# A graph network on one core: the lookup of target ids split between two phases

## The edit

The first 30 rounds of the lookup stay in the second phase, in a function of their own that is declared after `load_weights` (before, the lookup was a part of `index_edges`, which is declared ahead of it). The other 19 rounds run in the first layer, one for each of the first 19 groups: `pick` ahead of a group's normalisation, `choose` between the additions of the group before it. VectorE's program of the first layer is unrolled (`every_turn` for `turns`), and the copy of the ids to integers goes to that phase's end. The tables that both places need are allocated for both phases.

```diff
+FOUND_EARLY = 30
+class Targets:            # look_up (TensorE), pick, choose, finish (VectorE)
+    def look_up(self, pe):
+        for n, r in enumerate(self.rounds):
+            if n >= 2:
+                pe.wait_ge(self.s_picks, n - 1)
+            for k in range(FOUND_TILES):
+                last = spread_line(matmul, self.spread[n % 2][:, k * P:(k + 1) * P], m, m.edge_low, m.ident_half, r * FOUND_TILES + k)
+            last.then_inc(self.s_low, 1)
+            if n >= 1:
+                look(n - 1)
+        look(len(self.rounds) - 1)
+    def pick(self, dve, n):
+        if n < len(self.rounds):
+            dve.wait_ge(self.s_low, n + 1)
+            self.nc.vector.tensor_scalar(self.picks[n % 2][:, :], self.spread[n % 2], self.m.number[:, 0:1], None,
+                                         ALU.is_equal).then_inc(self.s_picks, 1)
+    def choose(self, dve, n, k):
+        ...
+        self.nc.vector.scalar_tensor_tensor(self.chosen[k][:, :], self.m.numbers[:, :], self.m.edge_high[:, t:t + 1], self.candidates[j % 2][:, 0:T],
+                                            ALU.is_equal, ALU.mult, accum_out=self.m.found[:, t:t + 1]).then_inc(self.s_found, 1)
 def index_edges(...):
-        for r in range(FOUND_ROUNDS):      # VectorE: pick, choose; TensorE: look_up
-            ...
-        steps.link(v.tensor_copy(m.dst_idx[BY_SRC][:, :], found[:, :]))
+def find_targets(nc, m, ctx, block, s_parts, tiles):
+    targets = Targets(nc, m, ctx, range(0, FOUND_EARLY), "early_", [tiles[:, i, :] for i in (0, 1)])
+    @block.tensor
+    def _(pe):
+        pe.wait_ge(s_parts, 1)
+        targets.look_up(pe)
+    @block.vector
+    def _(dve):
+        for n in range(FOUND_EARLY + 1):
+            targets.pick(dve, n)
             for k in range(FOUND_TILES):
+                targets.choose(dve, n - 1, k)
+        targets.finish(dve)
 def sum_source_rows(nc, m, x):
+        targets = Targets(nc, m, ctx, range(FOUND_EARLY, FOUND_ROUNDS), "late_")
+        @block.tensor
+        def _(pe):
+            targets.look_up(pe)
             def normalise(i, slot):
+                targets.pick(dve, g)
             def sums(g, slot):
                     if k == 0 and is_first(g):
+                        targets.choose(dve, g, 0)
                         continue
                     if k < G - 1:
-                        steps.link(ins)
+                        steps.inc(ins)
+                        if k < FOUND_TILES:
+                            targets.choose(dve, g, k)
+                        steps.wait()
-            turns(dve, body, steps, DEEP * (3 * G + 10), count=FOURS)
+            every_turn(body, FOURS)
             sums(NG - 1, DEEP - 1)
+            targets.finish(dve)
+            steps.link(v.tensor_copy(m.dst_idx[BY_SRC][:, :], m.found[:, :]))
 def build(...):
-            index_edges(nc, m, x, dst_columns, phase, block)
+            s_parts, tiles = index_edges(nc, m, x, dst_columns, phase, block)
             load_weights(nc, m, w, phase, block)
+            find_targets(nc, m, phase, block, s_parts, tiles)
```

More of the change, by code:

```diff
@@ L221, in begin_join, with begin_targets, sb @@
         self.rank, self.joined = sb("rank", [P, T]), sb("joined", [P, T])
+    def begin_targets(self):
+        self.target_tables = self.ctx.enter_context(ExitStack())
+        def sb(name, shape, dt=F32):
+            return self.target_tables.enter_context(self.nc.sbuf_tensor(name, shape, dt))
+        self.id_parts, self.edge_low = sb("id_parts", [P, 3, T], BF16), sb("edge_low", [TH, 2, P], BF16)
+        self.edge_high, self.numbers, self.number, self.found = sb("edge_high", [P, T]), sb("numbers", [P, T]), sb("number", [P, 1]), sb("found", [P, T])
     def sem(self, name):
@@ L448, in _, with __init__, sb, psum @@
                 at = (at + (7 if k > 8 else k)) % 2
+class Targets:
+    def __init__(self, nc, m, ctx, rounds, name, spread=None):
+        def sb(nm, shape, dt=F32):
+            return ctx.enter_context(nc.sbuf_tensor(name + nm, shape, dt))
+        def psum(nm):
+            return ctx.enter_context(nc.psum_tensor(name + nm, [P, 512], F32))
+        self.nc, self.m, self.rounds = nc, m, rounds
+        self.spread = spread or [psum(f"spread{i}")[:, :] for i in (0, 1)]
+        self.candidates = [psum(f"candidates{i}") for i in (0, 1)]
+        self.picks = [sb(f"picks{i}", [P, FOUND_TILES * P], BF16) for i in (0, 1)]
+        self.chosen = [sb(f"chosen{i}", [P, T]) for i in range(FOUND_TILES)]
+        self.s_low, self.s_picks, self.s_candidates, self.s_found = (
+            m.sem(name + n) for n in ("low_spread", "picks_made", "candidates", "found"))
+    def look_up(self, pe):
+        m, matmul = self.m, self.nc.tensor.matmul
+        def look(n):
+            pe.wait_ge(self.s_picks, n + 1)
+            for k in range(FOUND_TILES):
+                j = n * FOUND_TILES + k
+                if j >= 2:
+                    pe.wait_ge(self.s_found, j - 1)
+                for part in range(3):
+                    last = matmul(self.candidates[j % 2][:, 0:T], self.picks[n % 2][:, k * P:(k + 1) * P], m.id_parts[:, part, :],
+                                  start=part == 0, stop=part == 2)
+                last.then_inc(self.s_candidates, 1)
+        for n, r in enumerate(self.rounds):
+            if n >= 2:
+                pe.wait_ge(self.s_picks, n - 1)
+            for k in range(FOUND_TILES):
+                last = spread_line(matmul, self.spread[n % 2][:, k * P:(k + 1) * P], m, m.edge_low, m.ident_half, r * FOUND_TILES + k)
[9 more added lines that the diff above has]
+    def choose(self, dve, n, k):
+        if n not in range(len(self.rounds)):
+            return
+        j, t = n * FOUND_TILES + k, self.rounds[n] * FOUND_TILES + k
+        dve.wait_ge(self.s_candidates, j + 1)
+        if n >= 1:
+            dve.wait_ge(self.s_found, j - FOUND_TILES + 1)
+        self.nc.vector.scalar_tensor_tensor(self.chosen[k][:, :], self.m.numbers[:, :], self.m.edge_high[:, t:t + 1], self.candidates[j % 2][:, 0:T],
+                                            ALU.is_equal, ALU.mult, accum_out=self.m.found[:, t:t + 1]).then_inc(self.s_found, 1)
+    def finish(self, dve):
+        dve.wait_ge(self.s_found, len(self.rounds) * FOUND_TILES)
@@ L473, in index_edges @@
     line_dinv = sb("line_dinv", [TH, 2, P])
[L474 to L481, removed]
+    ids, parts_i, parts = sb("ids", [P, T], I32), sb("parts_i", [P, 3, T], I32), m.id_parts
+    line_edge, line_low_i, line_low = sb("line_edge", [TH, 2, P], I32), sb("line_low_i", [TH, 2, P], I32), m.edge_low
+    high, numbers, number = m.edge_high, m.numbers, m.number
+    s_ids_in, s_parts, s_numbers = (m.sem(n) for n in ("ids_in", "parts_made", "numbers_made"))
     tiles = ctx.enter_context(nc.psum_tensor("index_tiles", [P, 3, 512], F32))
@@ L610, in _ @@
         dve.wait_ge(s_numbers, 2)
[L612 to L619, removed]
-        for r in range(FOUND_ROUNDS):
[L622 to L627, removed]
-        steps.link(v.tensor_copy(m.dst_idx[BY_SRC][:, :], found[:, :]))
     @block.scalar
@@ L669, in _ @@
         last.then_inc(s_dinv_tile, 1)
-        def look_up(r):
-            pe.wait_ge(s_picks, r + 1)
-            for k in range(FOUND_TILES):
[L674 to L691, removed]
+    return s_parts, tiles
+def find_targets(nc, m, ctx, block, s_parts, tiles):
[8 more added lines that the diff above has]
+            targets.pick(dve, n)
+            for k in range(FOUND_TILES):
+                targets.choose(dve, n - 1, k)
+        targets.finish(dve)
 def load_weights(nc, m, w, ctx, block):
@@ L2464, in build @@
         m.end_phase()
+        m.begin_targets()
         with ExitStack() as phase, nc.Block() as block:
-            index_edges(nc, m, x, dst_columns, phase, block)
+            s_parts, tiles = index_edges(nc, m, x, dst_columns, phase, block)
             load_weights(nc, m, w, phase, block)
+            find_targets(nc, m, phase, block, s_parts, tiles)
         m.end_phase()
@@ L2471, in build @@
         m.end_phase()
+        m.target_tables.close()
         m.begin_join()
```

## The program it belongs to

```python
edge_index = jnp.stack([src, dst])
h = relu(layernorm(x))
x = x + L0(h, src, dst)     # sums h[src] per dst, linear, ReLU, batch norm
x = x + L1(relu(layernorm(x)), src, dst, edge_weight)   # attention per dst
x = x + L2(relu(layernorm(x)), src, dst)                # sums xw[dst] per src
x = x + L3(relu(layernorm(x)), edge_index)              # attention per src over dst rows
```

## Where the time went without the edit

| what | value |
|---|---|
| median of 3 runs | 3450.22 us (3449.76 to 3453.78) |
| the profiled execution, its time and its span | 3453.11 us, 3451.4 us |
| VectorE busy | 2465.0 us (71%) |
| GpSimd busy | 2153.2 us (62%) |
| TensorE busy | 1693.7 us (49%) |
| second phase, first word loads to the first gather of the next phase | 179.7 to 346.0 us |
| last gather of that phase begins; last store issued | 289.5 us; 292.0 us |
| first layer, first gather to its last copy | 346.0 to 607.4 us |

### Profiler output for the unedited kernel

The page is one execution under the profiler, slowest core; times in us unless marked ns, Lnnn a source line. Parts: engine busy times, 40 slices in busy tenths (PEclk is TensorE's granted clock), DMA queues, the critical chain, the costliest instruction groups (busy, mean ns, idle before and its releaser), DMA issues. The chain is left out here.

```text
span 3451.4 us, 32596 instructions
## 1 busy us (share of the span) xinstructions
PE 1693.7 (49%) x7891; PEld 1167.0 (34%) x7891; DVE 2465.0 (71%) x7059; ACT 1115.1 (32%) x2188; POOL 2153.2 (62%) x1991
## 2 busy tenths in 40 slices
PE   0146000676300007776354454189828888885763
PEld 0024000555200006666222122056514454443653
DVE  6768677555597679998888878466638888884542
ACT  0000344222100007777122111144417887783000
POOL 6762776677688876664000577677557777750776
PEclk9999555788655558878566566555557878786555
DMA  8392343011387754443452222244344444430332
GB/s 347 122 367 89 100 106 94 30 40 39 108 285 265 275 181 144 146 140 100 160 213 92 75 83 82 64 143 142 131 90 120 115 109 110 120 93 25 99 94 73
DMA packets 169843, 449.73 MB, mean 130 GB/s; under 512 B 41712, under 2 KB 71925, under 8 KB 169698
## 3 DMA queue, kind: packets, MB, share of 16 engines
q1 hardware_dynamic: 90232, 246.47, 21.1%
q0 software_dynamic: 62720, 124.22, 14.3%
q10 hardware_dynamic: 16746, 77.48, 5.7%
HBM read 220.85 MB, written 231.72 MB: 131 GB/s over the span
## 5 line engine op out<-in xcount | busy, mean ns | idle before, releaser
L800 POOL DMA_INDIRECT out_x<-f_row,tail_idx x392 | 416.2, 1062 | 543.5 <-DVE f_row L1825 319.1
L792 POOL DMA_INDIRECT dense_xd<-in_x,dst_idx x196 | 265.5, 1354 | 76.8 <-issue 59.7
L792 POOL DMA_INDIRECT at_hg<-h_table,src_idx x196 | 226.8, 1157 | 131.5 <-ACT at_h L1525 70.4
L2261 PE MATMUL kan_val<-kan_cube,w_kan 128*128 128x512 f32 (+1 forms) x672 | 287.9, 589 | 18.5 <-DVE kan_cube L2148 18.5
L800 POOL DMA_INDIRECT h_table<-t_d,tail_idx x196 | 226.7, 1157 | 74.3 <-issue 57.5
L2074 POOL DMA_INDIRECT kan_hd<-d_rows,place_dst x196 | 221.3, 1129 | 60.0 <-issue 60.0
L792 POOL DMA_INDIRECT l_got<-wide_rows,edge_no x196 | 186.2, 950 | 115.0 <-issue 59.4
L792 POOL DMA_INDIRECT kan_ys<-out_x,src_idx x196 | 218.3, 1114 | 59.7 <-issue 59.4
L792 POOL DMA_INDIRECT l_yd<-out_x,dst_idx x196 | 192.5, 982 | 69.7 <-issue 59.4
L2261 PEld LDWEIGHTS kan_val<-kan_cube,w_kan 128*128 128x128 f32 x672 | 139.7, 211 | 177.9 <-issue 102.7
L960 PE MATMUL f_join_candidates<-tail_steps,f_join_marks 128*128 128x393 bf16 x300 | 110.5, 521 | 124.4 <-DVE f_join_rows L1006 124.3
(11 more groups left out here) (443 smaller groups left out, 5802.0 us busy)
## 6 DMA issues: line engine op xcount, KB each, us to landing
bulk_rows<-in_x SPq DMA_DIRECT2D x55, 896.0 KB, 4.9
out_x<-bulk_rows ACTq DMA_DIRECT2D x55, 896.0 KB, 4.5
h_table<-more_zeros SPq DMA_DIRECT2D x36, 704.0 KB
h_table<-table_zeros SPq DMA_DIRECT2D x35, 704.0 KB
x_src<-l_got SPq DMA_DIRECT2D x28, 448.0 KB, 3.1
x_dst<-dense_xd ACTq DMA_DIRECT2D x28, 448.0 KB, 2.5
at_xs<-x_src SPq DMA_DIRECT2D x28, 448.0 KB, 3.5
at_xd<-x_dst SPq DMA_DIRECT2D x28, 448.0 KB, 3.6
```

Of the source, the lines that this page charges most:

```text
L792: pool.indirect_dma_start(out[:, k, :], None, table, bass.IndirectOffsetOnAxis(ap=idx[:, t:t + 1], axis=0)).then_inc(sem, 16)
L800: pool.indirect_dma_start(table, bass.IndirectOffsetOnAxis(ap=idx[:, t:t + 1], axis=0), rows[:, k, :], None, bounds_check=N - 1, oob_is_er ...
L2261: ins = nc.tensor.matmul(val_rows[slot][:, a:b], m.w_kan[:, n, :], part[:, a:b], start=n == 0, stop=n == parts - 1)
```

## Timing with the edit

Change in run time: +0.18%.

| | before | after the change |
|---|---|---|
| median, 20 runs each | 3453.16 us | 3459.18 us |
| lowest and highest | 3448.72, 3459.17 us | 3453.37, 3463.78 us |
| the profiled execution, its time and its span | 3453.11, 3451.4 us | 3456.55, 3454.8 us |

The ratio is 1.0018, with a 95% interval of 1.0012 to 1.0025: slower by 6 us, where 26 us had been forecast (3476 against the 3450 us from which the sum began). The traces show a loss of 18 us up to the end of the first layer. The rest is a gain in later phases: 12 us by the medians, 14.6 us in the two profiled executions.

The account below looks back on a forecast made before the run. VectorE was taken to end the second phase last, its lookup now waiting for the weight loads, and gathers to pace the first layer. 3450 + 21 + 5 = 3476 us, between 3465 and 3488, with chance 0.93 for slower.

Parts of the forecast that it names:

- The second phase was forecast to end 21 us later: Second phase: VectorE waits for the weight loads before arithmetic and 30 rounds, ending near 363.5 instead of 342.6 us.
- 2.5 had been allowed: Second phase: 2.5 us for the last weight load to land after its issue ends at 281.0, so VectorE stands until about 283.5.
- the allowance of 2 to 3 us for the start and for a slow TensorE: Second phase: 2 to 3 us on top of the 30 rounds' 69 us, for pipeline start and a possibly fallen TensorE clock.
- The 2.31 us: Second phase: time of one lookup round on VectorE, from 49 rounds between 220.1 and 333.5 us before the change.
- A round was forecast to cost VectorE 2.2 us in the first layer: First layer: about 2.2 us per round against 1.5 us spare per group; 19 rounds lag 13 to 19 us, mostly hidden.
- the layer to end 5 us later: First layer: plus 5 us at the phase's end, after row buffers hide most lag and nine groups without a round win time back.
- the sum itself, 3450 + 21 + 5: Whole kernel: 3450 us before, plus 21 in the second phase and 5 in the first layer, giving 3476 us.
- The way to the other side that had been named: Second phase: weights do not hold the lookup up, it ends near 300 us; total 3450 - 43 + 5, about 3412 us; faster: 0.05.

## Looking back

### Why the prediction was right in its direction and too high by 17 us

The main cause of the measured slowdown is the one that was forecast. The 30 rounds that stayed in the second phase were declared behind the weight arithmetic; VectorE waited there 61.88 us for the last weight load, and the first layer began 17.7 us later (363.7 against 346.0 us). Two kernels that changed the order alone show it from both sides: in the changed kernel with its 30 rounds put ahead of the weight arithmetic again the first layer began at 303.6 us, and that kernel took 3404.4 us, 51 us less than the kernel before on the same chip; in the kernel before with all 49 rounds put behind the weight arithmetic it began at 407.6 us, and that kernel took 3514.4 us, 59 us more. So the split of the lookup is a clear gain, and the place of one call turned it into a loss.

Point by point:

- The second phase was forecast to end 21 us later; it was 17.7 us. The weight loads came a little earlier than in the kernel before, on which the sum stood: the first at 266.7 instead of 270.9 us, the end of the last issue at 277.7 instead of 281.0 us. From there to its landing 4.0 us passed, where 2.5 had been allowed, so VectorE began the arithmetic at 281.70 and not at 283.5. And the allowance of 2 to 3 us for the start and for a slow TensorE was too large: after 65.6 us without work TensorE did begin slowly (four spreads took 0.63 us at 293.5 us and 0.39 us from 295.9 us on, when the granted clock stood at 1.00, that is 2.4 GHz), but the 30 rounds took 69.7 us, where 30 times 2.31 is 69.3. The 2.31 us are a mean that already holds such a start: before the change, too, the clock is on record as 1.00 only from 224.2 us, 4 us into the lookup.
- A round was forecast to cost VectorE 2.2 us in the first layer, and the layer to end 5 us later; both were mis-sized. The layer took 262.8 us against 262.5. A round costs VectorE about 1.5 us, all that it had to spare: seven additions with four choices between them took 3.55 us (475.67 to 479.22), seven additions alone 2.67 us, and a pick 0.67 us to the next instruction. An addition waits for the one ahead of it, and a choice issued between the two fills part of that wait: four choices of 0.41 us added 0.88 us. The pitch with a round, 8.85 us, is that of the gathers without one, 8.80 us, so hardly any lag built up for the row buffers to hide.
- The step that failed is the sum itself, 3450 + 21 + 5: it ends with the first layer and puts every later phase at its old length, without a reason. Of the 26 us that it forecast 6.0 came, and of the 20 us that were missing 3.3 lie in the second phase, 4.7 in the first layer and 12.0, the larger part, behind it: the end of the first layer was 18.0 us late, the end of the kernel 6.0 us by the medians. The phase right behind the first layer (the linear transform and batch norm, in which GpSimd scatters the transformed rows into a table) took 309.3 and 306.2 us in two executions of the changed kernel, against 318.6 and 320.6 us in two of the one before, which is 9 to 14 us. All of that lies in the scatters (217.5 and 214.4 us against 226.7 and 228.9): a scatter that begins 0.05 to 0.9 us into a VectorE instruction with two SBUF inputs ends 0.85 to 0.90 us after it and so takes up to 1.90 us instead of 0.98, and after the change fewer of them begin so.
- What shifts that pattern is not settled. A later start does not (all 49 rounds behind the weights: 318.4 us). Nor does VectorE's program of the first layer, unrolled and nothing else (316.9 us), nor TensorE work like the lookup's added to the first layer and nothing else (317.6 us). The kernel with the lookup back ahead of the weights, which has the lookup in the first layer too, has part of it (313.0 us). That the scatters collide with VectorE is shown in the timeline; that the lookup in the first layer sets off the other pattern is only seen to go together with it, in three profiles against five. The eight profiles first part 15 us into that phase, over how long TensorE's second group of products took (1.80 to 3.33 us, by the clock granted); whether that decides the pattern was not tested.

The way to the other side that had been named, that the weights do not hold the lookup up, was forecast at 3412 us; the kernel in which they do not took 3404 us. That is 51 us less than the kernel before on the same chip, where 38 had been forecast: its first layer began 42.4 us earlier (forecast: 43) and took 262.5 us as before (forecast: 5 more), and 8 us were won behind it.

### What to carry to other kernels

A piece of work that is moved into a function of its own also moves in the order of every in-order engine that runs it: look up, in the trace, the latest wait of whatever is now declared ahead of it. Work of one round can be free where an engine waits in each group for a fixed pace, if it fits into that wait, and instructions put between dependent ones can cost less than their own length. A phase in which GpSimd issues scatters or gathers all the time can change by some 10 us though nobody touched it, as one did here, so such a phase's scatters are compared by their busy time before a change elsewhere is given credit or blame.

### What the runs showed of the hardware that had not been expected

- GpSimd's time for a scatter grows by VectorE instructions with two inputs in SBUF, `tensor_tensor` and `scalar_tensor_tensor` in fp32: 1.90 us against 0.98 us when VectorE begins 0.05 us ahead. What counts is the moment: begun 0.05 to 0.9 us into such an instruction of 1.09 us, a scatter ended 0.85 to 0.90 us after it; begun in its first 0.03 us the scatter kept its 0.98 us and VectorE took 0.03 to 0.07 us longer. With one input in PSUM no scatter was longer (0 of 18 cases). A gather behaved alike: in the attention phase of the kernel before, one begun at 1386.02 us, 0.20 us into a sum of two SBUF tensors, took 1.70 us against 0.94.
- The pattern of these collisions holds for many groups in a row (before the change 10 scatters began 0.51 us into the instruction that makes `t_fix`) and can differ between two kernels that enter the phase with the same program: 34.4 us of it in one, 25.1 us in the other, in a stretch of some 310 us.
- SyncE's first weight load, which waits for the zero writes ahead of it, came at 266.7 to 267.6 us in the three profiles where VectorE and TensorE stood at that time, and at 270.7 to 271.6 us in the five where they ran the lookup. The reason was not looked into.
